# Turning the first half's activations on TensorE and VectorE in place of transposing DMAs

**Profile.** How to read it: one execution, slowest core, us unless ns; L and a number is a source line. 1 busy time by engine, 2 the same in 40 slices (tenths; PEclk the granted TensorE clock), 3 DMA queues, 4 the chain that set the end, 5 groups by cost and what they waited for, 6 DMA issues and landing times.

```text
span 5225.1 us, 43915 instructions; the slowest of 8 cores (5166.5 to 5225.1 us)
## 1 busy us (share of the span) xinstructions
PE 3814.6 (73%) x15944; PEld 1437.2 (28%) x15944; DVE 1314.5 (25%) x1808; ACT 403.4 (8%) x661; POOL 316.6 (6%) x601
## 2 busy tenths in 40 slices
PE   2289898998987627105999996646699999866640
PEld 1132233333322213002333332212233333322210
DVE  6614434434344132401111110000022221100003
ACT  0001211111122000000000000000011110000000
POOL 0000000000000000000000001111100000011110
PEclk9987799999998768557999999979999999999985
DMA  2210202101100633332333344333444443233343
GB/s 80 69 21 16 40 13 38 25 14 32 21 17 17 114 115 90 125 63 50 65 65 65 65 73 66 60 62 58 79 106 119 113 99 65 35 59 59 59 89 153
DMA packets 257062, 335.20 MB, mean 64 GB/s; under 512 B 153796, under 2 KB 198853, under 8 KB 246101
## 3 DMA queue, kind: packets, MB, share of 16 engines
q0 software_dynamic: 85856, 180.46, 21.4%
q1 hardware_dynamic: 170998, 151.93, 9.3%
HBM read 445.62 MB, written 58.72 MB: 97 GB/s over the span
## 4 chain that ended last, share of the span: by engine, by line
PE 64%; DMA 16%; DVE 9%; issue 5%; SPq 4%; ACT 1%; DVEq 0%; another core or an unknown queue 0%; POOL 0%; ACTq 0%; POOLq 0%
PE p_gu L917 24%; DMA wdTt<-wd 9%; PE p_sc L457 5%; PE p_sc L469 4%; PE p_sc L505 4%; PE p_wo L712 4%; PE p_gu L1027 4%; SPq L838 4%; PE p_srow L1195 2%; PE p_gu L920 2%; PE p_pv L1193 2%; DMA xrest<-x 2%; DVE statst L295 2%; PE p_sc L551 2%; DVE xnfmt L361 2%
## 5 line engine op out<-in xcount | busy, mean ns | idle before, releaser
L1027 PE MATMUL p_gu<-wdTt,hmidt 128*128 128x512 bf16 x1408 | 379.4, 393 | 403.7 <-DMA wdTt<-wd 303.6
L917 PE MATMUL p_gu<-xn2ht,wgTt 128*128 128x512 bf16 x2816 | 641.5, 381 | 8.4 <-DVE rowLt L879 8.4
L917 PE MATMUL p_gu<-xn2ht,wuTt 128*128 128x512 bf16 x2816 | 638.4, 380 | 0.0
L948 DVE TENSOR_SCALAR gust<-p_gu,sutt 128x512 f32<-128x512 f32 x176 | 132.2, 751 | 1102.4 <-PE p_gu L922 1101.2
L917 PEld LDWEIGHTS p_gu<-xn2ht,wgTt 128*128 128x128 bf16 x2816 | 262.0, 98 | 376.4 <-issue 87.4
L917 PEld LDWEIGHTS p_gu<-xn2ht,wuTt 128*128 128x128 bf16 x2816 | 261.1, 98 | 365.5 <-issue 74.7
L712 PE MATMUL p_wo<-woTt,aott 128*128 128x512 bf16 x1024 | 228.1, 386 | 180.7 <-DMA aott<-aosp 145.4
L1027 PEld LDWEIGHTS p_gu<-wdTt,hmidt 128*128 128x128 bf16 x1408 | 119.1, 99 | 653.0 <-issue 572.5
L570 ACT ACTIVATE p_sbt<-p_sc 128x512 bf16<-128x512 f32 x352 | 203.8, 596 | 1053.3 <-PE p_sc L554 1053.2
L1054 DVE TENSOR_TENSOR v2spt<-p_gu,sd_bct 128x512 f32<-128x512 f32 x32 | 22.1, 692 | 1023.9 <-PE p_gu L1036 1002.3
L938 ACT ACTIVATE gust<-p_gu,sgtt 128x512 f32<-128x512 f32 x176 | 120.9, 687 | 1841.7 <-PE p_gu L922 1828.1
(11 more groups left out here) (118 smaller groups left out, 3014.6 us busy)
## 6 DMA issues: line engine op xcount, KB each, us to landing
wgTt<-wg POOLq DMA_DIRECT2D x88, 512.0 KB, 5.1
wuTt<-wu POOLq DMA_DIRECT2D x88, 512.0 KB, 7.0
wdTt<-wd POOLq DMA_DIRECT2D x352, 128.0 KB, 2.9
xtilet<-x SPq DMA_DIRECT2D x16, 1024.0 KB, 5.9
aott<-aosp SPq DMA_DIRECT2D x32, 512.0 KB, 4.1
xrest<-x SPq DMA_DIRECT2D x16, 1024.0 KB, 6.9
r2sp<-v1ht SPq DMA_DIRECT2D x16, 1024.0 KB, 4.8
v2sp<-v2spt SPq DMA_DIRECT2D x64, 256.0 KB, 2.1
```

The source lines that it names most:

```text
L917: t.matmul(bank.p[:, :], wsl[:, j * D + dc * 128:j * D + (dc + 1) * 128], xn2h[:, dc * 1024 + tc * 512:dc * 1024 + (tc + 1) * 512], start= ...
L1027: ins = t.matmul(pd_banks[ti].p[:, :], hmid[:, hb * 1024 + ti * 128:hb * 1024 + (ti + 1) * 128], wdT[:, j * 512:(j + 1) * 512], start=(hb ...
```

**Old kernel.**

| | us |
|---|---|
| time, median of 2 runs | 5329.91 (5197.38 and 5462.43) |
| time of the profiled execution | 5226.66 |
| its span on the slowest core | 5225.1 |
| PE busy | 3814.6 (73%) |
| DVE busy | 1314.5 (25%) |
| `p_cs` (L855) waiting for `xn2ht<-n2pt`, once | 295.9 |
| `wgTt` loads (L900) waiting for `xn2ht<-n2pt`, once | 81.7 |

**Reference program.**

```python
x = layernorm(x + attn(x, ...))            # x: (8, 2048, 2048)
def qlinear(x, wq, scale):
    W = (wq.astype(float32) - 128.0) * scale[:, None]
    return einsum('bsd,hd->bsh', x, W)
gate = silu(qlinear(x, wq_gate, s_gate))   # 2048 -> 5632
up   = qlinear(x, wq_up, s_up)             # 2048 -> 5632
x = layernorm(x + qlinear(gate * up, wq_down, s_down))
```

**Modification.** For the first half alone, the 128 transposing DMAs give way to 128 transposes on TensorE against the identity, each into one of six bf16 PSUM tiles, and 128 copies on VectorE from PSUM to `xn2ht`. The PSUM tiles of the feed-forward block are allocated after them. The second half keeps its DMAs.

```diff
-        hmid = sba(p4s, "hmidt", [128, NHB * 1024], BF16)
-        p4p = ExitStack()
-        (the eight PSUM tiles of the feed-forward block, moved below)
+        hmidt = sba(p4s, "hmidt", [128, NHB * 1024], BF16)
+        hmid = hmidt
...
         emit_rebuild_loads(0)
-        for ti in range(4):
-            emit_transpose_tile(0, ti)
-        for ti in range(4, 8):
-            emit_late_load(0, ti)
-            emit_transpose_tile(0, ti)
-        t_trall[0] = [s_tr[i].tok for i in range(8)]
+        ptr = ExitStack()
+        trb = [Bank(es_psum_bf16(nc, ptr, "p_trz%d" % i)) for i in range(6)]
+        for ti in range(8):
+            if ti >= 4:
+                emit_late_load(0, ti)
+            st0 = reb[0]
+            for c in range(ND):
+                bank = trb[(ti * ND + c) % 6]
+                def f(t, ...):
+                    if c == 0:
+                        wt(t, t_ld)
+                    wt(t, bank.freed)
+                    ins = t.transpose(bank.p[:, 0:128],
+                                      n2p[:, (ti % 4) * D + c * 128:(ti % 4) * D + (c + 1) * 128],
+                                      ident[:, :])
+                    bank.used = s_pe.inc(ins)
+                blk.tensor(f)
+                def f(dve, ...):
+                    wt(dve, bank.used)
+                    dve.wait_ge(s_dve.h, s_dve.n)
+                    ins = dve.tensor_copy(xn2h[:, c * 1024 + ti * 128:c * 1024 + (ti + 1) * 128],
+                                          bank.p[:, 0:128])
+                    bank.freed = s_dve.inc(ins)
+                blk.vector(f)
+            t_trtile[(0, ti)] = s_pe.tok
+        ptr.close()
+        t_trall[0] = [s_pe.tok, s_dve.tok]
+        (the eight PSUM tiles b_gu, b_cs, b_s2, b_x are allocated here)
         emit_colsum(0)
         reb[0]["prb"].close()
         emit_gate_up(0)
```

More of the change, by code:

```diff
@@ L1113, in build_nc, with f @@
         emit_rebuild_loads(0)
-        for ti in range(4):
-            emit_transpose_tile(0, ti)
-        for ti in range(4, 8):
-            emit_late_load(0, ti)
-            emit_transpose_tile(0, ti)
-        t_trall[0] = [s_tr[i].tok for i in range(8)]
+        ptr = ExitStack()
[6 more added lines that the diff above has]
+                bank = trb[(ti * ND + c) % 6]
+                def f(t, ti=ti, c=c, bank=bank, n2p=st0["n2p"], t_ld=st0["t_n2p"][ti]):
+                    if c == 0:
[6 more added lines that the diff above has]
+                blk.tensor(f)
+                def f(dve, ti=ti, c=c, bank=bank, xn2h=st0["xn2h"]):
+                    wt(dve, bank.used)
[7 more added lines that the diff above has]
+        t_trall[0] = [s_pe.tok, s_dve.tok]
+        p4p = ExitStack()
+        b_gu = [Bank(psa(p4p, "p_gu%d" % i, [128, 512])) for i in range(4)]
+        b_cs = Bank(psa(p4p, "p_cs2", [128, 512]))
+        b_s2 = [Bank(psa(p4p, "p_s20", [128, 512])), Bank(psa(p4p, "p_s21", [128, 512]))]
+        b_x = Bank(psa(p4p, "p_x2", [128, 512]))
+        pd_banks = b_gu + b_s2 + [b_cs, b_x]
         emit_colsum(0)
```

**Predicted.** The prediction took 128 serial transposing DMAs (166 us) to bound the stretch before the first gate product; 54 us of transposes and copies instead saves 112 us. From 5197 and 5227 us that gives about 5090 us, range 5050 to 5150 us.

**Effect.** Faster: a run takes 2.2% less time than it did.

| | before | changed |
|---|---|---|
| median time, us | 5190.71 (10 runs) | 5089.2 (11 runs) |
| ratio, 95% interval | | 0.9776 [0.9758, 0.9794] |
| profiled execution, us | 5226.66 | 5063.93 |
| its span, slowest core, us | 5225.1 | 5062.3 |
| first load issued to column sums, median of 8 cores, us | 171.0 (168.1 to 173.0) | 49.6 (48.3 to 50.5) |

The medians hold some disturbed runs, in which the cores of one half of the chip or both show a lower granted clock; the ratio leaves them out, and without them the two kernels take 5188 and 5072 us on average. By the ratio the change saves 0.0224 x 5188 = 116 us (107 to 126 us). Between the two profiled spans lie 163 us, more than the change is worth: on core 0 the first load was issued at 2228.25 us before and at 2173.61 us after, 54.6 us apart ahead of anything that was changed.

What follows compares the result with a forecast made beforehand.

Steps and rivals of the forecast that it cites:

- That the transposes alone bounded the stretch, by their own pace: Between attention and first gate product: 128 transposing DMAs take 166.3 us, about 1.3 us a block; loads do not set it.
- That VectorE would set the new pace, and not TensorE or the loads: In the new transposes: TensorE can run six blocks ahead, so VectorE's copies set the pace; loads are no worse.
- The bound of 53 us for the loads: First-half tile loads: eight tiles, one after the other at 6.67 us each, would need 53 us.
- The size of that pace: VectorE's copies: 0.384 us a block, or 0.457 at the slower pace; 128 blocks take 49 or 58.5 us, 54 taken.
- The sum: Whole kernel: 166 us of DMAs removed, 54 us of transposes and copies added, 112 us saved, all on the chain.
- its two starting points: Times of the kernel before from which 112 us was taken: the lower measured 5197 us and the profiled 5227 us.
- The chance of 0.60 for a gain over 2%: Whole kernel: 0.60 for faster by over 2%, 0.36 for within 2%, 0.04 for slower by over 2%.
- That the column sums might start at a better clock and give one or two us more: Column sums after the transposes: they may start at a clock above 0.50, giving one or two us more.
- The way to the other side: First gate and up stretch, some 720 us: without a long rest before it, clock 0.8 would cost 180 us, time about 5265.
- That nothing else moves: After the stretch: gate, up and down products follow in series and are left alone, so all 112 us saved count.

**Why the prediction was right.**

The main cause: in the first half, 128 transposing DMAs ran one after the other at about 1.28 us each, with TensorE and VectorE idle and the chain waiting for all of them. The same blocks through TensorE and VectorE go at 0.325 us each. The stretch from the first load to the column sums fell from 171.0 to 49.6 us, 121.4 us, and the kernel's time by 116 us (107 to 126 us). With half of the blocks back on the DMAs, 64 of them took 84.1 us (median of the cores) and the stretch 91.4 us, and of the 116 us gained 66 were left; with the 128 DMAs run beside the gate and up products instead, where nothing waited, the time stayed at 0.9762 of before, against 0.9776 for the change.

- **That the transposes alone bounded the stretch, by their own pace.** Right. The column sums' idle time was ended by the DMAs, and with half as many of them the pace was 1.31 against 1.28 us, each the median of the cores.
- **That VectorE would set the new pace, and not TensorE or the loads.** Right. TensorE starts at 0.275 us a block and then waits for copies. With every transpose and copy done twice the stretch grew by 42.7 us, so the loads were not what it waited for. The bound of 53 us for the loads, one after the other at 6.67 us, was too high, and taken seriously it would have set the pace against 49 us of copies: the last load was issued 27.8 us after the first, and TensorE waited for none but the first.
- **The size of that pace.** This term was mis-sized: 0.384 to 0.457 us a block was forecast, 0.325 us was measured. The price was taken from a tensor-scalar operation of the same shape (344 ns) less the 73 ns by which such a one exceeds a copy at 512 columns; that gives 271 ns, and the copy takes 225 ns. The gap of about 0.1 us from one VectorE instruction to the next was right. For 128 blocks that made 54 us of a term that is 43 us (2180.93 to 2224.12 us on core 0).
- **The sum.** 112 us forecast, 116 us by the ratio and 121 us in the stretch itself. That the forecast of 5090 us meets the median of 5089.2 us is luck: the comparable time is 5072 us. The forecast was 18 us above it, since 112 us off its two starting points, 5197 and 5227 us, give 5085 and 5115 us, and both points lie above the 5188 us of the kernel before. The chance of 0.60 for a gain over 2% was well placed: the interval ends at 0.9794.
- **That the column sums might start at a better clock and give one or two us more.** Wrong. The granted clock stayed at 0.50, 1.2 GHz, all through the transposes, and the first 16 column sums took 5.88 against 5.89 us. The Trainium skill, page "TensorE: Matmul & The Clock Gate", section "Part 4: PE-mode transpose", says that full clock does not engage for them and gives about 275 ns for one in a kernel; the trace agrees, with a clock of 0.50 and a median of 265 ns.
- **The way to the other side,** that the gate and up products without a rest ahead of them would be granted 0.8. It did not happen: the stretch was granted 1.00 in both kernels and took 724.0 us before and 724.1 us after (medians of the cores).
- **That nothing else moves.** Right within what can be told. From the column sums to the end the medians are 2824.1 us before and 2827.9 us after, in profiles whose cores spread by 28 and 21 us.

Splitting the transposing DMAs over a second queue was not tried. The Trainium skill, page "DMA: Bandwidth & Descriptors", section "DMA Transpose (X-bar)", says that two transposing streams in flight at once on one core can silently corrupt each other; no run here shows that.

**What to carry to other kernels.**

A string of small transposing DMAs cost its count times about 1.3 us where something waited for the last of them, and nothing that could be measured where it ran beside full matmul work. So look first at whether TensorE is idle during them: where it is, transposes against the identity with a copy behind them are four times as fast (0.325 us a block), and where it is not, the DMAs can stay. And compare two profiles stage by stage from a common event: here the spans differed by 163 us, of which 55 us lay ahead of the change.

**What the runs showed of the hardware that was not expected.**

- The pace of a transposing DMA for a 128x128 bf16 block from SBUF to SBUF moves little with what runs beside it: 1.28 us alone with the loads (1.26 to 1.29 over the cores), 1.31 us beside TensorE's and VectorE's half (1.29 to 1.34), and 1.32 us beside the gate and up products and their weight loads (1.31 to 1.33), where core 7 has (2401.4 - 2234.7) / 127 = 1.31 us.
- A granted clock of 0.50 with TensorE busy for 15.39 of 19.10 us: a high busy share by transposes did not raise it. With every transpose done twice it stayed at 0.50 for all 85 us of them, and was 0.84 and then 1.00 some 3 to 5 us into the column sums. The column sums start at the low level, as they did after a long idle time in the kernel before.
- A copy of 128 bf16 columns from PSUM takes 225 ns where a tensor-scalar operation with two per-partition operands on the same shape takes 344 ns, a gap of 119 ns.
- The same attention code on core 0 was granted 0.80 in one profiled execution and 0.94 in another over the same 340 us.
